# Two local attention layers: one run over both layers, products by head, softmax totals by a product with ones

### What is the reference?

```python
def local_attention(q, k, v):                # 8 heads of 64, windows of 64
    ...
    bk, bv = (look_around(bk), look_around(bv))
    sim = jnp.einsum('bhwid,bhwjd->bhwij', bq, bk)
    mask = (i < j) | (i > j + WINDOW) | (j == -1)
    sim = jnp.where(mask, -jnp.finfo(sim.dtype).max, sim)
    attn = jax.nn.softmax(sim, axis=-1)
    out = jnp.einsum('bhwij,bhwjd->bhwid', attn, bv)
    return out.reshape(b, h, n, d)

def _layer(x, wqkv, qs, ksc, wo, lg, lb, w1, b1, w2, b2):
    qkv = shift_token(x) @ wqkv
    ...                                      # heads, l2norm, scales, rotary_xpos
    x = x + local_attention(q, k, v) @ wo
    h = layernorm(shift_token(x)) * lg + lb
    a, g = jnp.split(h @ w1 + b1, 2, axis=-1)
    return x + (a * gelu(g)) @ w2 + b2       # called twice
```

### What does the change do?

The two layers become one block with 16 steps, unrolled where three steps of a layer were a loop; the weights and tables of both are loaded at its start. Scores are made one head at a time, from the 64 rows of that head into its 64 rows of the bank. The mix is made one head at a time too, into 64 rows and 256 columns of a bank, and two products with ones put the totals of the exponentials into the other 256 columns. The probabilities are no longer scaled; VectorE inverts the totals in the bank and multiplies while it moves the mixed values out. ScalarE no longer sums or moves mixed values, and the copies of values into `across` are made by DMA.

```diff
 
 
-def local_layer(core, layer, tail):
-
-
+def local_layers(core, tail):
 
 
     nc, dram = core.nc, core.dram
-    name = f"local{layer}"
...
-        q_t = sb("q_t", [P, 2, CH, WINDOWS, P])
+        q_t = sb("q_t", [P, 2, CH, WINDOWS, HD])
         k_t = sb("k_t", [P, 2, CH, 2, 2, 64])
         values, across = sb("values", [P, PT, INNER]), sb("across", [P, 2, INNER])
-        peak, total = sb("peak", [P, 2, WINDOWS]), sb("total", [P, 2, WINDOWS])
+        peak, ones = sb("peak", [P, 2, WINDOWS]), sb("ones", [P, HD])
+        shares = sb("shares", [P, SEQ])
...
-            for i in range(STEADY):
+            for i in range(STEPS):
                 for u in range(UNITS):
-                    slot(i, u, True)
-            with eng.Fori(STEADY, PAIRS - 2) as i:
-                for u in range(UNITS):
-                    slot(i, u, True)
-            for i in (PAIRS - 2, PAIRS - 1):
-                for u in range(UNITS):
-                    slot(i, u, i < PAIRS - 1)
+                    slot(i, u, i < STEPS - 1)
...
-            for to, what in ((wqkv, "wqkv"), (wo, "wo"), (w1, "w1"), (w2, "w2"), (cols, "cols")):
-                sp.dma_start(to[:], dram[f"{name}_{what}"]).then_inc(weights_in, 16)
-            sp.dma_start(tables[:], dram["rotary"]).then_inc(weights_in, 16)
-            sp.dma_start(scales[:].rearrange("p a b d -> p (a b d)"),
-                         dram[f"{name}_scales"].partition_broadcast(P)).then_inc(weights_in, 16)
+            for l in range(LAYERS):
+                for to, what in ((wqkv, "wqkv"), (wo, "wo"), (w1, "w1"), (w2, "w2"), (cols, "cols")):
+                    sp.dma_start(to[:, l], dram[f"local{l}_{what}"]).then_inc(weights_in, 16)
+                sp.dma_start(tables[:, l], dram["rotary"]).then_inc(weights_in, 16)
+                sp.dma_start(scales[:, l].rearrange("p a b d -> p (a b d)"),
+                             dram[f"local{l}_scales"].partition_broadcast(P)).then_inc(weights_in, 16)
             sp.dma_start(ident16[:], dram["identity16"]).then_inc(weights_in, 16)
             sp.dma_start(masks[:], dram["window"]).then_inc(weights_in, 16)
+            for s in range(2 * STEPS):
+                for t, low in enumerate((slice(64, P), slice(0, 64))):
+                    sp.wait_ge(a_down, a_number(s - 1, f"v{t}") + 1)
+                    sp.dma_start(across[low, s % 2, :], values[low, 2 * (s % 2) + t, :]).then_inc(across_in[s % 2], 16)
...
-                    last = pe.matmul(bank[:, w * P:(w + 1) * P], q_t[:, j, c, w, :], keys, start=False,
-                                     stop=(w == WINDOWS - 1))
+                    for half in range(2):
+                        low = slice(half * HD, (half + 1) * HD)
+                        last = pe.matmul(bank[low, w * P:(w + 1) * P], q_t[low, j, c, w, :], keys[low], start=False,
+                                         stop=(w == WINDOWS - 1))
                 last.then_inc(scores_up, 1)
...
-                pe.wait_ge(probs_done, n + 1)
+                pe.wait_ge(exp_done, n + 1)
...
                 at = slice(c * P, (c + 1) * P)
-                pe.matmul(obank[:, 0:2 * P], values[:, 2 * j, at], probs_t[:, 0:2 * P], start=True, stop=True)
-                pe.matmul(obank[:, 2 * P:3 * P], across[:, j, at], probs_t[:, 2 * P:3 * P], start=True, stop=True)
-                pe.matmul(obank[:, 3 * P:4 * P], values[:, 2 * j + 1, at], probs_t[:, 3 * P:4 * P],
-                          start=True, stop=True).then_inc(o_up, 1)
+                by_head = probs_t[:].rearrange("p (w h q) -> p w h q", w=WINDOWS, h=2)
+                for rows, first, end in ((values[:, 2 * j, at], 0, 2), (across[:, j, at], 2, 3),
+                                         (values[:, 2 * j + 1, at], 3, 4)):
+                    for half in range(2):
+                        low = slice(half * HD, (half + 1) * HD)
+                        last = pe.matmul(obank[low, first * HD:end * HD].rearrange("p (w q) -> p w q", q=HD), rows[:, low],
+                                         by_head[:, first:end, half, :], start=True, stop=True)
+                for half in range(2):
+                    low = slice(half * HD, (half + 1) * HD)
+                    last = pe.matmul(obank[low, SEQ:2 * SEQ].rearrange("p (w q) -> p w q", q=HD), ones[:],
+                                     by_head[:, :, half, :], start=True, stop=True)
+                last.then_inc(o_up, 1)
...
-                    low = slice(64, P) if t == 0 else slice(0, 64)
-                    act.activation(values[:, 2 * at + t, :], bank[:], ACT.Identity)
-                    act.activation(across[low, at, :], bank[low], ACT.Identity)
-                    act.drain()
-                    act.sem_inc(a_down, 1)
-                    return
+                    last = act.activation(values[:, 2 * at + t, :], bank[:], ACT.Identity)
...
-                    rows = bank[:].rearrange("p (c w k) -> p c w k", c=CH, w=2)
-                    for half in range(2):
-                        low = slice(half * HD, (half + 1) * HD)
-                        act.activation(q_t[low, at, :, 2 * t:2 * t + 2, low], rows[low], ACT.Identity)
-                    act.drain()
-                    act.sem_inc(a_down, 1)
-                    return
+                    last = act.activation(q_t[:, at, :, 2 * t:2 * t + 2, :],
+                                          bank[:].rearrange("p (c w k) -> p c w k", c=CH, w=2), ACT.Identity)
...
                     last = act.activation(probs[:, u % 2, w, :], sbank[u % 2][:, w * P:(w + 1) * P], ACT.Exp,
-                                          bias=peak[:, u % 2, w:w + 1], accum_out=total[:, u % 2, w:w + 1])
+                                          bias=peak[:, u % 2, w:w + 1])
...
-            def take_mixed(i, u):
-                j, c = divmod(u, CH)
-                act.wait_ge(o_up, i * UNITS + u + 1)
-                by_head = obank[:].rearrange("p (w h q) -> p w h q", w=WINDOWS, h=2)
-                for half in range(2):
-                    low = slice(half * HD, (half + 1) * HD)
-                    act.activation(mixed_t[low, c, j, :].rearrange("p (w q) -> p w q", w=WINDOWS),
-                                   by_head[low, :, half, :], ACT.Identity)
-                act.drain()
-                act.sem_inc(o_down, 1)
...
+            pool.memset(ones[:], 1.0)
             pool.wait_ge(tables_ready, 1)
             pool.drain()
+            pool.sem_inc(ones_ready, 1)
...
-            def normalise(i, u):
-
-                pool.wait_ge(share_ready, i * UNITS + u + 1)
-                pool.tensor_tensor(probs[:, u % 2], probs[:, u % 2], total[:, u % 2, :].unsqueeze(2).broadcast_to(
-                    [P, WINDOWS, P]), ALU.mult).then_inc(probs_done, 1)
...
-            dve.memset(q_t[:], 0.0)
...
-            def invert_total(i, u):
-                dve.wait_ge(exp_done, i * UNITS + u + 1)
-                dve.reciprocal(total[:, u % 2, :], total[:, u % 2, :]).then_inc(share_ready, 1)
-
-            def frame(s, j, h, invert):
+            def take_mixed(i, u):
+                j, c = divmod(u, CH)
+                dve.wait_ge(o_up, i * UNITS + u + 1)
+                dve.reciprocal(shares[:], obank[:, SEQ:2 * SEQ])
+                dve.drain()
+                dve.tensor_tensor(mixed_t[:, c, j, :], obank[:, 0:SEQ], shares[:], ALU.mult).then_inc(o_down, 1)
...
-                invert = lambda: None
-                if has_next or u + 1 < UNITS:
-                    invert = lambda: invert_total(*ahead(i, u + 1))
-                frame(2 * i + j, j, h, invert)
+                frame(2 * i + j, j, h)
+                if not (i == 0 and u == 0):
+                    take_mixed(*unit_before(i, u))
                 late(i, u)
...
-            local_layer(core, 0, None)
-            core.end_of_block()
-            local_layer(core, 1, Tail(core, "local1", keep_rows=False, turned=True))
+            local_layers(core, Tail(core, "local", keep_rows=False, turned=True))
```

More of the change, by code:

```diff
@@ L2461, in _ @@
             fresh(PAIRS - 1)
-def local_layer(core, layer, tail):
+def local_layers(core, tail):
     nc, dram = core.nc, core.dram
-    name = f"local{layer}"
+    name = "local"
+    LAYERS = 2
+    STEPS = LAYERS * PAIRS
     HEADS, HD = 8, 64
@@ L2486, in live, with layer_of, pair_at, seq_at @@
     def live(s):
-        return not isinstance(s, int) or 0 <= s < SEQS
+        return 0 <= s < 2 * STEPS
     def frame_items(s):
         return [[item for item in slot if live(s + ahead_of[item])] for slot in frame_slots]
[L2493 to L2497, removed]
+    frame_base, base = {}, 0
+    for s in range(FIRST, 2 * STEPS):
+        frame_base[s] = base
+        base += sum(len(slot) for slot in frame_items(s))
     def a_number(s, item):
-        return frame_base(s) + [x for slot in frame_items(s) for x in slot].index(item)
+        return frame_base[s] + [x for slot in frame_items(s) for x in slot].index(item)
+    def layer_of(step):
+        return step // PAIRS
```

(109 more changed lines are left out.)

17 lines of the change are left out of this document (7 added, 10 removed).

### What did one profiled run look like?

The page is one execution under the profiler, slowest core; times in us unless marked ns, Lnnn a source line. Parts: engine busy times, 40 slices in busy tenths (PEclk is TensorE's granted clock), DMA queues, the critical chain, the costliest instruction groups (busy, mean ns, idle before and its releaser), DMA issues. The chain is left out here.

```text
span 3943.1 us, 55530 instructions
## 1 busy us (share of the span) xinstructions
PE 2936.7 (74%) x15488; PEld 1986.3 (50%) x15489; DVE 2252.1 (57%) x5890; ACT 2041.7 (52%) x4808; POOL 1416.6 (36%) x1324
## 2 busy tenths in 40 slices
PE   4549995575953868888688886999739538587798
PEld 1117762354951546655465553555439514454576
DVE  7858874520135676664777863666511457795344
ACT  4446643422633268886688864777516436210232
POOL 0002221124133166663666632444342443264000
PEclk8769997876986789999899997999859869798799
DMA  3430002131841000000000002444358412000000
GB/s 67 72 72 6 5 10 82 32 116 50 238 123 43 1 23 1 1 0 1 23 1 1 0 1 84 123 126 116 92 155 232 135 49 82 18 1 0 23 0 21
DMA packets 188744, 219.71 MB, mean 56 GB/s; under 512 B 24593, under 2 KB 155522, under 8 KB 188162
## 3 DMA queue, kind: packets, MB, share of 16 engines
q1 hardware_dynamic: 173826, 194.28, 17.6%
q0 software_dynamic: 8192, 16.79, 1.4%
q10 hardware_dynamic: 6528, 6.29, 1.1%
HBM read 165.42 MB, written 40.36 MB: 52 GB/s over the span
## 5 line engine op out<-in xcount | busy, mean ns | idle before, releaser
L2936 POOL TENSOR_TENSOR local_size<-local_size,local_half_powers 128x8 f32<-128x8 f32 x128 | 256.4, 2003 | 201.3 <-DVE local_size L3002 197.3
L2640 PE MATMUL bank<-local_wqkv,local_shifted 128*128 128x512 f32 x384 | 211.7, 642 | 58.9 <-DVEq L2994 24.9
L1067 DVE TENSOR_TENSOR moe_outs<-bank,moe_record 128x128 f32<-128x128 f32 x160 | 46.2, 291 | 318.6 <-PE bank L763 276.0
L843 ACT ACTIVATE moe_hid<-bank,moe_record 128x128 f32<-128x128 f32 x640 | 182.4, 369 | 86.7 <-PE bank L750 76.6
L883 POOL DMA_INDIRECT moe_found<-moe_sorted_outs,moe_slots x128 | 122.7, 959 | 253.4 <-DMA moe_sorted_outs<-moe_outs 181.6
L1581 POOL TENSOR_TENSOR ssm_decay<-ssm_decay,ssm_future 128x1024 f32<-128x1024 f32 x64 | 137.3, 2146 | 210.2 <-DMA ssm_decay<-ssm_sums_of 210.2
L763 PE MATMUL bank<-moe_seconds,moe_hid 128*128 x1280 | 179.5, 285 | 10.8 <-ACT moe_hid L843 6.5
L2824 ACT ACTIVATE local_probs<-bank,local_peak 128x128 f32<-128x128 f32 x512 | 181.6, 378 | 10.2 <-issue 8.6
L4023 POOL TENSOR_TENSOR rwkv_added<-rwkv_values_of,rwkv_rows_of 128x256 f32<-128x256 f32 x128 | 80.1, 626 | 287.1 <-PE bank L3998 204.5
L750 PE MATMUL bank<-moe_rows_t,moe_record 128*128 128x128 f32 x1280 | 179.5, 286 | 0.0
L2928 POOL TENSOR_TENSOR local_turned_part<-local_raw,local_tables 128x512 f32<-128x512 f32 x128 | 165.6, 1294 | 27.7 <-ACT local_raw L2803 26.4
(11 more groups left out here) (590 smaller groups left out, 8557.4 us busy)
## 6 DMA issues: line engine op xcount, KB each, us to landing
moe_record<-in_moe_records_dram SPq DMA_DIRECT2D x160, 322.0 KB
ssm_decay<-ssm_sums_of SPq DMA_DIRECT2D x64, 768.0 KB, 4.9
mamba_decay<-mamba_sums_of SPq DMA_DIRECT2D x16, 768.0 KB
moe_sorted_rows<-moe_found SPq DMA_DIRECT2D x20, 512.0 KB, 6.5
moe_rows_in<-moe_sorted_rows SPq DMA_DIRECT2D x80, 128.0 KB
moe_sorted_outs<-moe_outs SPq DMA_DIRECT2D x80, 128.0 KB
rwkv_kept<-rwkv_keep SPq DMA_DIRECT2D x8, 768.0 KB, 15.3
rwkv_gate<-rwkv_kept SPq DMA_DIRECT2D x8, 512.0 KB, 3.5
```

Of the source, the lines that this page charges most:

```text
L843: last = act.activation(hid[:, k % 2, f, :], hbank[k % 2][:, f * UNIT:(f + 1) * UNIT], ACT.Gelu_apprx_tanh, bias=record[:, k, B1 + f:B1 + ...
L2640: pe.matmul(bank[:], shifted[:, at, t * P:(t + 1) * P], wqkv[:, part * INNER:(part + 1) * INNER], start=True, stop=True).then_inc(a_up, 1)
L2936: pool.tensor_tensor(part, part, half_powers[:], ALU.pow).then_inc(scaled, 1)
```

### How long did it take before?

| what | value |
|---|---|
| time, median of 3 (range) | 3942.1 us (3941.9 to 3947.2) |
| the profiled execution's own time | 3944.9 us |
| its span | 3943.1 us |
| busy, share of the span: PE, DVE, ACT, POOL | 74%, 57%, 52%, 36% |
| mean granted clock of PE | 0.864 |
| local layers: from the first barrier to the last | 1387 to 2394 us |

### Did it help?

The kernel now needs 2.6% more time.

The changed kernel takes 4045.5 us, the median of 8 runs (4039.8 to 4050.6), against 3944.7 us for the kernel before in the same sessions. The ratio is 1.0259 (95% interval 1.0241 to 1.0277): slower by about 101 us.

The account below looks back on a forecast made before the run. No engine was full before; VectorE would set the pace after: 694 + 246 = 940 us busy, 1040 with gaps and idle ends, 1085 with some 45 of waits, against 1007. Predicted 4020 us, range 3965 to 4090.

Parts of the forecast that it names:

- VectorE would set the pace: Local layers: VectorE, taking the mixed values out, becomes the limiting engine; 1085 us against 1007, about 78 us slower.
- 694 + 246 = 940: VectorE's busy us over the local layers: 694 before plus 246 for reciprocal and multiply, less the narrow reciprocal.
- The price of the reciprocal: VectorE's reciprocal of 128x256 in each unit, estimated at 1.67 us from a 128x512 one of 3339 ns.
- The rival outcome: VectorE's 256-column reciprocal runs at the multiply's 0.42 us; closed gap counts in full, about 3900 us; chance of faster 0.11.
- The merge of the two layers: The 70 us between the local layers' steady stretches close up, but most of their work must be done all the same.
- TensorE's added work: Score, mix and ones products on TensorE, half products partly overlapping: an estimated 0.9 us more a unit, 115 us.
- The mix, taken to cost the same: TensorE's mix in the local layers: 12 instructions for 6, with the same columns in all.
- The other outcome named in the prediction: Half products on TensorE don't overlap at all: over 2 us more a unit, 4090 us; no separate chance given.
- The term that was too small: Local layers beyond VectorE's busy time: 60 us gaps, 40 us idle at the ends, some 45 us in-order waits.
- an estimated third of its work: ScalarE's loss in the local layers: accumulator reads, mixed-value moves, half the query moves, copies into `across`.

### Why was the prediction right, and which of its sizes were off?

The main cause of the measured outcome, shown: VectorE's reciprocal of the softmax totals, 128x256 elements in place of 128x4. One of them takes 1752 ns, and there are 128: 224 us of busy time in local layers of 1110 us. With a copy of the same 256 columns in its place (420 ns) and all else the same, the kernel takes 3926 us instead of 4045 us, 119 us less and below the 3948 us of the kernel before beside it.

Point by point:

- That VectorE would set the pace was right. It went from 694 to 921 us of busy time, where 694 + 246 = 940 had been forecast, while the kernel before had no full engine. The new instructions less the narrow reciprocal were 257 us; the total stayed below 940 because VectorE's other work fell by 30 us, which the forecast had not counted: 7 of them were the clearing of `q_t`, and why the rest fell was not looked into. With the take of the mixed values moved earlier in the slot, VectorE was busy 92% of the middle stretch, and the kernel, 4009 us, was still slower than before.
- The price of the reciprocal was right. It had been read from the one wide reciprocal elsewhere in the program, 128x512 in 3339 ns, halved to 1.67 us; it was 1.75 us. A line through that price and the 172 ns for 4 columns would have given 1.74 us. The rival outcome, a reciprocal at the price of a multiply, did not come. The run with the copy (420 ns) also priced it: the time would have been 3926 us, not the 3900 us named.
- The merge of the two layers was taken for nearly nothing, because its work has to be done all the same. By itself the merge gave 53 us (3895 us with the merge alone, 3948 us for the kernel before beside it), as the engines had idle time at the joint of the layers that no other work filled. What it is worth in the changed kernel, where VectorE sets the pace, was not measured.
- TensorE's added work was sized at nearly twice what it was. The forecast was 0.9 us more a unit, with half-size products that only partly overlap. The score instructions, 2048 of 64 rows by 64 columns, took 72 ns net each where 1024 of full size had taken 136 ns (busy time over count), while each still lasted as long as a full one, so the two heads' products run side by side almost without loss. The mix, taken to cost the same, fell from 182 to 145 us, and the ones took 89 us. Scores, mix and ones together went from 321 to 381 us of busy time, 0.47 us a unit. With the softmax as before, the products by head were a gain: 3874 us against 3895 us with full-width products. Which part of that change gave the 21 us, TensorE's products or ScalarE's fewer moves (its busy time fell from 780 to 659 us), was not taken apart. The other outcome named in the prediction, no overlap at all and 4090 us, is refuted by these rows. It had also been put at over 2 us a unit, where the rows that it was drawn from give 1.8 (8 score instructions of 136 ns and four with ones of 174 ns).
- The term that was too small is the time in which VectorE is not busy. The forecast for the local layers was 1085 us (940 busy, 145 for short gaps, the two ends and waits between engines that run in a fixed order); they took 1110 us, 189 us beyond VectorE's busy time. VectorE's largest wait was for the scores, 67 us. Part of the loss is the place of the new work: VectorE emptied the bank behind the rotation, at the end of its slot, and TensorE's next mix waited 106 us in all for that one bank. With the reciprocal and the multiply moved forward in the slot, behind the sum of squares, this wait was 24 us and the time 36 us less. So the forecast of 78 us more against 101 measured came out close partly by luck: VectorE's total was 19 us too high and the rest 44 us too low.
- ScalarE was to lose an estimated third of its work; it lost a quarter, 197 of 777 us of busy time. Nothing in the sum hung on it.

Put together, the steps from the kernel before are: the merge, minus 53 us; products by head with their fewer moves on ScalarE, minus 21 us; the softmax totals by a product with ones and the scaling in VectorE's move, plus 171 us. They add up to 97 us, where 101 were measured beside another set of runs of the kernel before. Of these 171, what the reciprocal costs more than a copy is 119. The products with ones, put alone beside the old softmax, are about 10 us, within the noise of that comparison (3883 against 3874 us). The last 40 or so are left by subtraction: VectorE still does a copy and a multiply of 256 columns there, late in its slot. With the copy in place, taking the mixed values earlier gave some 10 us (3916 against 3926 us), also within the noise. How the rest divides was not tried.

What the change took off ScalarE and GpSimd, 197 and 131 us of busy time, did not pay for what it put on VectorE. ScalarE had been fuller than VectorE (777 against 694 us), so that work had a reason to leave it; but VectorE took on more than ScalarE lost and became the fullest engine. GpSimd had been the emptiest, 589 us.

### What carries over to other kernels?

Count the elements of a reciprocal before moving it. Dividing after the product instead of before it shrinks the multiply (from 512 to 256 columns a partition here), but when the totals come back spread over the output's layout, the reciprocal grows from 4 to 256 columns a partition, and on VectorE that growth cost 119 us, more than the 74 us that the rest of the change saved. When several changes are bundled, undo them one at a time: this one hid 74 us of gain behind 171 us of loss, and the softmax kept as it was with the other two parts gives 3874 us.

### What did the runs show of the hardware?

A reciprocal in f32 from a bank is far dearer for each element than a copy: 1752 ns for 256 columns and 3341 ns for 512, so 6.2 ns for each further column; a copy of 256 columns took 420 ns. Here are the two widths in the kernel after, groups by shape:

```profile
L3017 DVE RECIPROCAL local_shares<-bank 128x256 f32<-128x256 f32 x128 | 224.3, 1752 | 5.6 <-PE bank L2707 1.9
...
L1338 DVE RECIPROCAL attn_share<-bank 128x512 f32<-128x512 f32 x1 | 3.3, 3341 | 0.0
```

The Trainium skill, in "VectorE: DVE Perf Modes", section "First, the fixed hardware budget", says that a reciprocal runs as a hardware division whose steps are repeated eight times. The slope in this trace agrees in kind: 6.2 ns a column, against about 1 ns between a multiply of 256 columns (425 ns, one operand in a bank) and one of 512 (691 ns, in SBUF).

Products of two heads that use different rows and different columns of the array ran side by side: 16 score instructions took 1.09 us at full clock where 8 of full size took 1.05 us. A half-size instruction by itself lasts as long as a full one, 269 against 275 ns in the median, so the gain is overlap and not a shorter instruction. The Trainium skill, in "TensorE: Matmul & The Clock Gate", section "Part 3: Packing small matmuls — row/col tiling", says that products at different tile positions run at the same time; by that rule the trace agrees. Here it held for two products into different partitions of the same bank.

TensorE's clock was lower after one of the longer waits of the changed kernel. TensorE sat idle for 2.4 us before 1701.84 us, waiting for ScalarE; from 1703 to 1705 us its granted clock was 0.50, the lower of its two levels (1.2 and 2.4 GHz), and the same 16 score instructions took 1.97 us. From 1706 us on the clock was full again:

```profile
1701.84 0.85 PE L2738 MATMUL bank<-ident,local_late_shifted 128*128 128x128 f32 x4 [2.43 <-ACTq L2882]
1702.48 0.63 PE L2667 MATMUL bank<-local_masks,local_ident 128*128 128x512 bf16 x1
1703.05 1.97 PE L2675 MATMUL bank<-local_k_t,local_q_t 64*64 64x128 f32 x16
```

Over 800 us in the middle of the local layers the granted clock was 0.93 in the changed kernel and 0.98 with the softmax put back:

```profile
1450.00:2250.00 800.00, 708.03 (x5505) 455.00 (x5504) 612.08 (x1277) 611.19 (x1785) 540.73 (x407) 0.98 0.05 11
```

TensorE's busy time in the local layers was 876 us with the reciprocal and 834 us with the copy in its place, for the same 6368 instructions, at a granted clock of 0.91 and 0.94. That difference is no added work. How much of the 119 us between the two kernels went through the slower clock was not separated.
